# The first layer's causal mask on transposed weights: from a GpSimd select to a bf16 TensorE product

## The edit

A 128x128 table `mask_t` (bf16) holds -1e30 where the query is ahead of the key and 0 elsewhere. In the first layer's steps, after the selector products of a key block, two more products (one a head) multiply the identity with this table and add it to the diagonal square of the transposed scores, ahead of the exponential. GpSimd's select and its semaphore are gone, and the value products wait for the exponentials alone.

```diff
+    halfs["mask_t"] = np.where(p[None, :] < p[:, None], NEG, 0.0)
...
-        t_ps = sem("t_ps"); exps = sem("exps"); masked = sem("masked")
+        t_ps = sem("t_ps"); exps = sem("exps")
...
                         mm = pe.matmul(score_t_ps(n, h, i), sel[head_rows(h), h // 4, :], M3[n % 2][head_rows(h), q0:T],
-                                       start=False, stop=True, skip_group_check=True)
+                                       start=False, stop=layer_of(n) == 1, skip_group_check=True)
+                    if layer_of(n) == 0:
+                        for h in (2 * p, 2 * p + 1):
+                            mm = pe.matmul(score_t_ps(n, h, i)[:, 0:P], identb, tabb("mask_t"),
+                                           start=False, stop=True, skip_group_check=True)
...
-            pe.wait_ge(masked if layer_of(n) == 0 else exps, 8 * n + 2 * g + 2)
+            pe.wait_ge(exps, 8 * n + 2 * g + 2)
...
-        def pool_mask(pool, s):
-
-            n, p = t_pair(s)
-            if n is not None and layer_of(n) == 0:
-                pool.wait_ge(exps, s + 1)
-                settle(pool)
-                a = 2 * p % NPT
-                w = PTa[:, a:a + 2, :].rearrange("p h (i q) -> p (h i) q", i=2)[:, :, 0:P]
-                pool.affine_select(w, w, [[0, 4], [1, P]], ALU.is_ge, 0.0, base=0, channel_multiplier=-1).then_inc(masked, 1)
...
-                pool_mask(pool, s - 1)
```

## The program it belongs to

```python
h = _L0_tok_ref(...)                                   # (8, 256, 256)
h = concatenate([cls_tok, h], axis=1)                  # (8, 257, 256)
# first layer (_L0_attn_ref), per head:
scores = einsum('bhtd,bhsd->bhts', q, k) / sqrt(D)
causal = triu(ones((T, T), dtype=bool), k=1)
scores = where(causal, -inf, scores)
att = softmax(scores, axis=-1)
y = einsum('bhts,bhsd->bhtd', att, v)
# second layer (_L0_ffn_ref): the same without a mask, then the experts
```

## Baseline

| what | before |
|---|---|
| time, median of 3 (lowest to highest) | 968.14 us (968.01 to 971.96) |
| the profiled execution's own time; its span | 974.39 us; 972.4 us |
| busy over the span: TensorE, VectorE, ScalarE, GpSimd | 748.7, 490.8, 325.7, 358.5 us |
| chain that ended last, shares: TensorE, VectorE, DMA, GpSimd | 62%, 19%, 8%, 2% |
| 177 to 440 us (first to last select), busy: TensorE, VectorE, ScalarE, GpSimd | 219.40, 154.56, 125.47, 123.77 us |
| granted TensorE clock in that stretch | 0.90 of full speed |
| waits of the value products on the select | 1.2 us, 2 times |

### Its profile

How to read it: one execution, slowest core, us unless ns; L and a number is a source line. 1 busy time by engine, 2 the same in 40 slices (tenths; PEclk the granted TensorE clock), 3 DMA queues, 4 the chain that set the end, 5 groups by cost and what they waited for, 6 DMA issues and landing times.

```text
span 972.4 us, 19125 instructions
## 1 busy us (share of the span) xinstructions
PE 748.7 (77%) x7124; PEld 549.0 (56%) x7125; DVE 490.8 (50%) x1547; ACT 325.7 (33%) x509; POOL 358.5 (37%) x469
## 2 busy tenths in 40 slices
PE   0046476788689788898888999988885299999996
PEld 0046143455455556665565666665543298888885
DVE  8993435654754565655346445435213443343332
ACT  0001131554554454343434434433331132223220
POOL 6682150442653444552333542422213112222221
PEclk9999985897899799999999999999896599999998
DMA  3017510000000000000000000000006931111110
GB/s 107 0 34 198 193 52 0 1 1 1 2 1 2 1 2 1 2 1 1 2 1 23 1 23 23 1 23 23 23 23 216 345 117 43 57 49 44 38 48 1
DMA packets 31780, 42.00 MB, mean 43 GB/s; under 512 B 14003, under 2 KB 22732, under 8 KB 31440
## 3 DMA queue, kind: packets, MB, share of 16 engines
q1 hardware_dynamic: 25456, 29.03, 9.2%
q0 software_dynamic: 3072, 8.42, 3.0%
q10 hardware_dynamic: 3168, 3.41, 1.2%
HBM read 31.90 MB, written 9.99 MB: 43 GB/s over the span
## 4 chain that ended last, share of the span: by engine, by line
PE 62%; DVE 19%; DMA 8%; issue 6%; ACT 3%; POOL 2%; ACTq 0%; DVEq 0%; POOLq 0%
PE psT L791 9%; PE psB L822 7%; PE psT L979 5%; PE psB L993 5%; PE psB L795 5%; DMA rows<-x_rows,idx 4%; PE psB L816 4%; PE psT L682 3%; PE psB L704 3%; DMA out<-rows 3%; PE psB L873 3%; DVE SJ L1374 2%; PE psB L692 2%; PE psB L742 2%; DVE NM L1378 2%
## 5 line engine op out<-in xcount | busy, mean ns | idle before, releaser
L791 PE MATMUL psT<-QF,KM 32*128 32x257 f32 (+2 forms) x1024 | 154.5, 392 | 23.6 <-ACT PT L1140 9.3
L795 PE MATMUL psB<-KM,QF 32*128 32x256 f32 (+2 forms) x1024 | 150.0, 414 | 7.3 <-DVE NM L1374 6.5
L1378 DVE TENSOR_REDUCE NM<-psB 128x2 f32<-128x512 f32 x128 | 82.5, 687 | 112.7 <-PE psB L795 112.7
L1374 DVE CUSTOM_DVE_ANT_0 SJ<-psB,tableb 128x129 bf16<-128x129 f32 (+1 forms) x256 | 76.4, 356 | 101.7 <-PE psB L795 101.5
L791 PEld LDWEIGHTS psT<-QF,KM 32*128 32x128 f32 x1024 | 81.8, 194 | 63.1 <-issue 36.7
L795 PEld LDWEIGHTS psB<-KM,QF 32*128 32x128 f32 x1024 | 88.3, 200 | 13.9 <-DVE NM L1374 10.6
L1142 ACT ACTIVATE PT<-psT 128x1028 f32<-128x1028 f32 x64 | 65.8, 1028 | 87.9 <-PE psT L802 78.2
L979 PE MATMUL psT<-xT,rows 128*128 128x128 f32 x768 | 93.3, 282 | 0.0
L979 PEld LDWEIGHTS psT<-xT,rows 128*128 128x128 f32 x768 | 90.3, 197 | 0.9
L1610 DVE TENSOR_SCALAR rows<-psT,b1t 128x128 f32<-128x128 f32 x192 | 54.1, 345 | 68.2 <-PE psT L979 68.2
L993 PE MATMUL psB<-w,rows 128*128 x384 | 86.7, 380 | 0.0
(11 more groups left out here) (326 smaller groups left out, 1428.9 us busy)
## 6 DMA issues: line engine op xcount, KB each, us to landing
w<-in_w SPq DMA_DIRECT2D x8, 1024.0 KB, 13.4
w1a<-in_w SPq DMA_DIRECT2D x8, 512.0 KB, 7.0
w1b<-in_w SPq DMA_DIRECT2D x8, 512.0 KB, 13.9
x_rows<-rows SPq DMA_DIRECT2D x7, 513.0 KB, 4.0
x_lane<-xs_sb ACTq DMA_DIRECT2D x32, 64.0 KB, 2.4
rows<-x_lane SPq DMA_DIRECT2D x28, 64.0 KB, 2.5
wqkv<-in_wqkv SPq DMA_DIRECT2D x2, 768.0 KB, 6.5
x_rows<-rows ACTq DMA_DIRECT2D x2, 513.0 KB, 10.5
```

The costliest lines, as they stand in the source:

```text
L791: pe.matmul(score_t_ps(n, h, i), key_of(n, h, slice(1 + i * P, 1 + (i + 1) * P)), query_of(n, h, slice(q0, T)), start=True, stop=False, sk ...
L795: mm = pe.matmul(score_ps(m, h, i), query_of(m, h, slice(1 + i * P, 1 + (i + 1) * P)), key_of(m, h, slice(0, 1 + (i + 1) * P) if layer_of( ...
L1374: e = dve.tensor_tensor_reduce(SJ[:, h % 2, j, 0:1 + (j + 1) * P], score_ps(n, h, j), tabb("mask")[:, P * (1 - j):T], 1.0, NEG, ALU.add, A ...
L1378: e = dve.tensor_reduce(NM[n % 2][:, :, c:c + 1], bank(5 + h % 2)[:, :].rearrange("p (j q) -> p j q", j=2), AX, ALU.max)
```

## A guess before measuring

TensorE was taken to bound the first layer's score steps. The added products cost 18 us after hiding and the freed GpSimd gives 10 us back, so about 8 us slower: 976 us, range 960 to 990 us.

## Measured

Run time went up by 2.6%.

The changed kernel takes 994.49 us (median of 4 runs, 990.83 to 1003.18) against 968.6 us for the kernel before on the same chip: 1.0258 times as long, 95% interval 1.022 to 1.0296. That is 26 us slower, outside the predicted 960 to 990 us.

A forecast was written before the change was run, and what follows sets the result against it.

The forecast's parts named there:

- What bounds the stretch: First layer's 64 score steps, 177 to 440 us: TensorE, busy for 219.40 of 263 us, was said to bound them.
- The products' price: Four added 128x128 products per first-layer step on TensorE: 0.18 to 0.22 us a pair, 23 to 28 us for 128 pairs.
- the turn: TensorE going from 32-row products to a 128-row one: said to cost a further 0.05 to 0.1 us.
- What TensorE's idle time hides: First layer: a quarter to a third of the added products' price falls into TensorE's idle time, leaving 16 to 20 us.
- What the freed GpSimd gives back: Select gone from GpSimd's queue: a third to a half of TensorE's 24.4 us waits on yb and hn go, 8 to 12 us.

## Looking back

### Why the prediction was wrong

**The main cause.** A pair of 128-row products was put between the 32-row products of a step's two key blocks. TensorE had overlapped the two blocks on different row groups; the pair needs all rows, and in the trace it begins only behind the 32-row products ahead of it and holds back those behind it. This costs 0.48 us in each of 64 steps (1.74 us a step as changed, 1.26 us with the same four products behind the last 32-row product), 31 us in all; the columns of the four products make the other 0.24 us by which a step grew. How the 0.48 us divides between emptying the engine and the lost overlap was not tried apart. With the four products moved to the front of the step, and the select gone as in the change, the kernel took 967.08 us, 0.9919 of the kernel before, instead of 1.0258.

**What bounds the stretch: right.** TensorE was said to bound the first layer. Its busy time rose by 39.4 us and its idle time fell by 16.0 us, which is the 23.4 us by which the first layer grew.

**The products' price: the step that failed.** The prediction took 0.18 to 0.22 us for a pair, 23 to 28 us for 128 pairs: 0.13 us for the two products, and 0.05 to 0.1 us for going from 32-row products to a 128-row one. The rise of the step from 1.02 to 1.74 us is 0.36 us a pair, 46 us. The price of the products themselves was read rightly (0.06 us each, 0.24 us for four in a row at the end of a step). The mis-sized term is the turn. It was read from a place where 128-row products follow a finished step (0.15 us from selectors to product), and taken as a small price at each of two turns. At the end of a step it is no new price, since a full-row product came there before too. In the middle it is 0.48 us, because it also undoes an overlap that the timeline of before showed: 257-column products of the second block began 0.20 us ahead of the first block's selectors. The Trainium skill, in TensorEngine Tiling (Array Packing), section Tiling Modes, says that changing the tiling mode drains TensorE; the trace agrees, with weight loads of the mask that began only after 0.32 us and 0.33 us in which no load ran, in the two places of the step. Over the 128 pairs these pauses make 43.2 us; with the same products on 32 rows they make 0.8 us.

**Not the number of products.** With the same 256 products on 32 rows and the select kept, the kernel took 981.3 us; on 128 rows, the select kept too, 1004.85 us. Nor the later exponential: with the change TensorE's waits for exponentials fell, from 9.3 to 5.4 us.

**What TensorE's idle time hides: right by the times, less by the profile.** A quarter to a third of the products' price was said to fall into idle time. With the select kept the products cost 33 us of the 46 us (1004.85 against 971.39 us), so 28% did not show. In the profile of that run TensorE was idle for 33.9 us of the first layer, against 42.5 us before: 8.6 us, 19% of the 46 us.

**What the freed GpSimd gives back: right in size, half right in its path.** 8 to 12 us was said, all by shorter waits of TensorE on hn (the normed rows, made with GpSimd's roots) and yb (made with GpSimd's rotary products). Taking the select out was worth 10.0 us where the products stood first (977.1 to 967.08 us), and 0.9% of the time before, some 9 us, with the pair in the middle (1.0348 to 1.0258). The waits on hn and yb together fell by less: from 25.0 to 20.0 us with the products first, from 23.5 to 16.7 us with the pair in the middle. They fell mainly on hn (12.7 to 6.8 us in the second case, and yb 10.8 to 9.9 us). In the profiles, one of each kernel, the rest is TensorE's busy time in the first layer for the same products: it fell from 232.8 to 226.4 us and from 266.4 to 261.3 us, at a higher granted clock (0.93 to 0.96 and 0.91 to 0.93). Whether taking the select out raised the clock was not tried, so that the size came out right is in part luck.

**The sum with the right term.** 8 us slower was forecast, and 26 us were measured. With the turn at its measured price the sum is 46 us, less 28%, which is 33 us; less 10 us given back it is 23 us slower. The 28% and the 10 us are themselves read from runs, so this says only that the parts add up to within 3 us.

### What to carry to other kernels

Before putting a full-row product among 32-row products, look at the timeline for products of the next group that begin ahead of the last of this one: here the full-row product took that overlap away, and its own columns were the smaller part of the price (0.24 of 0.72 us). Put such products where full-row products stand already, at a step's front or end. Work taken off an engine that TensorE hardly waited for directly (1.2 us) was still worth 9 to 11 us here; other work stood behind it in that engine's order.

### What was not expected of the hardware

- The records of a step show products of different 32-row groups starting out of the order of the program: the second block's 257-column products of the row scores (psB) at 349.15 us, the first block's selectors, which stand before them in the program, at 349.35 us. With a 128-row pair between the blocks this is gone (363.51 us, after the pair at 363.28 us).
- Four 128-row products in a row cost 0.24 us a step at the end and 0.32 us at the front, 15 to 20 us over 64 steps, yet with the select kept the kernel with the products at the front was only 0.4% slower. In its one profile TensorE's idle time in the first layer fell by only 2.1 us (42.5 to 40.4 us), and its busy time rose by 10.9 us (221.9 to 232.8 us), less than the 20 us of the products, at a granted clock of 0.93 against 0.90 before. That the clock makes the difference is argued, not shown.
